# Post-norm with one power, router products ahead of scale and shift, and an earlier turn of the last row maxima

**Profiler page.** The page is one execution under the profiler, slowest core; times in us unless marked ns, Lnnn a source line. Parts: engine busy times, 40 slices in busy tenths (PEclk is TensorE's granted clock), DMA queues, the critical chain, the costliest instruction groups (busy, mean ns, idle before and its releaser), DMA issues.

```text
span 654.2 us, 12800 instructions
## 1 busy us (share of the span) xinstructions
PE 569.8 (87%) x4565; PEld 460.5 (70%) x4566; DVE 301.5 (46%) x612; ACT 211.8 (32%) x343; POOL 302.3 (46%) x432
## 2 busy tenths in 40 slices
PE   2878999999999979883136999999999999999993
PEld 2755566666666645442125999999999999999992
DVE  7445486888777886331794222322222223222210
ACT  2522354766556654441101221122122112211220
POOL 3384354577575630354073344444444444444422
PEclk9987799999999998886567999999999999999998
DMA  8500000010110100109981122122212222222221
GB/s 224 170 2 1 3 3 3 3 35 4 34 35 3 36 31 7 34 5 403 364 265 33 25 42 40 32 33 40 40 32 32 40 40 32 35 37 40 32 24 16
DMA packets 27090, 37.71 MB, mean 58 GB/s; under 512 B 2712, under 2 KB 22960, under 8 KB 27056
## 3 DMA queue, kind: packets, MB, share of 16 engines
q1 hardware_dynamic: 18400, 25.25, 11.5%
q0 software_dynamic: 7680, 10.49, 10.0%
q10 hardware_dynamic: 976, 1.51, 0.9%
HBM read 27.39 MB, written 9.58 MB: 57 GB/s over the span
## 4 chain that ended last, share of the span: by engine, by line
PE 79%; DVE 9%; POOL 4%; issue 3%; ACT 2%; DMA 1%; SPq 1%; POOLq 0%; DVEq 0%; ACTq 0%
PE m_ps L1238 24%; PE s_ps L1238 22%; PE o_ps L1238 17%; PE st_ps L1238 13%; DVE mx L942 2%; PE o_ps L1541 1%; DVE vals L1178 1%; DVE ohp L1180 1%; DMA xin<-x 1%; PE m_ps L1394 1%; ACT xt L698 1%; SPq L413 1%; PE m_ps L1340 1%; DMA xg<-xn_rows,g_idx 0%; PE m_ps L1349 0%
## 5 line engine op out<-in xcount | busy, mean ns | idle before, releaser
L660 POOL DMA_INDIRECT out<-yb,s_idx x40 | 75.6, 1890 | 101.2 <-DVE yb L1219 99.7
L942 DVE TENSOR_REDUCE mx<-s_ps 128x4 f32<-128x1024 f32 x64 | 77.9, 1218 | 60.5 <-PE s_ps L1238 60.4
L753 ACT ACTIVATE pt<-st_ps 128x1024 f32<-128x1024 f32 x64 | 65.5, 1024 | 70.9 <-PE st_ps L1238 70.8
L1238 PE MATMUL s_ps<-kr,qm 32*128 32x256 f32 x512 | 79.2, 430 | 10.3 <-DVE mx L942 10.3
L1238 PEld LDWEIGHTS s_ps<-xgt,w1c 128*128 128x128 f32 x640 | 76.3, 196 | 1.9 <-ACT xgt L851 0.9
L1238 PE MATMUL s_ps<-xgt,w1c 128*128 128x128 f32 x640 | 76.6, 279 | 0.5 <-ACT xgt L851 0.5
L1238 PE MATMUL st_ps<-qm,km 32*128 32x256 f32 x512 | 75.2, 412 | 1.9 <-ACT pt L753 1.9
L1238 PEld LDWEIGHTS st_ps<-xgt,w1c 128*128 128x128 f32 x640 | 74.5, 192 | 2.0 <-ACT xgt L851 1.0
L1238 PE MATMUL st_ps<-xgt,w1c 128*128 128x128 f32 x640 | 74.8, 275 | 0.7 <-ACT xgt L851 0.7
L1238 PE MATMUL o_ps<-w_sb,ht 128*128 x320 | 72.4, 379 | 0.0
L1238 PE MATMUL m_ps<-w_sb,ht 128*128 x320 | 72.4, 379 | 0.0
(11 more groups left out here) (247 smaller groups left out, 813.7 us busy)
## 6 DMA issues: line engine op xcount, KB each, us to landing
w_sb<-w SPq DMA_DIRECT2D x16, 1024.0 KB, 11.9
out<-h SPq DMA_DIRECT2D x8, 256.0 KB, 2.5
xn_rows<-xn SPq DMA_DIRECT2D x8, 256.0 KB, 2.6
xin<-x SPq DMA_DIRECT2D x8, 128.0 KB, 4.6
xin<-x ACTq DMA_DIRECT2D x8, 128.0 KB, 5.9
wq_raw<-w_qkv SPq DMA_DIRECT2D x1, 768.0 KB, 6.6
xg<-xn_rows,g_idx POOLq DMA_INDIRECT x40, 2.8
out<-yb,s_idx POOLq DMA_INDIRECT x40, 4.1
```

Source lines behind the costliest of these rows:

```text
L660: pool.indirect_dma_start(out[:, :], bass.IndirectOffsetOnAxis(s_idx[:, par, :], 0), yb[:, par, :], None, compute_op=ALU.add).then_inc(y_a ...
L753: act.activation(pt[:, n % 4, :, :, :].rearrange("p r t q -> p (r t q)"), st_ps[:, :], ACT.Exp, scale=1.0 / HD ** 0.5).then_inc(exp_done, 1)
L942: dve.tensor_reduce(out=mx[:, i % 2, :, col0:col0 + 2], in_=s_ps[:, :].rearrange("p (r t k) -> p t r k", r=2, t=2), op=ALU.max, axis=AX.X) ...
L1238: return pe.matmul(out_, lhs, rhs, start=start, stop=stop)
```

**Old kernel.**

| what | value |
|---|---|
| time, median of 3 | 653.43 us (651.87 to 656.19) |
| profiled execution: its own time, its span | 656.02 us, 654.2 us |
| TensorE busy | 569.8 us, 87% of the span |
| VectorE, ScalarE, GpSimd busy | 301.5, 211.8, 302.3 us |
| chain that ended last | PE 79%, DVE 9%, POOL 4%, issue 3%, ACT 2% |
| mean granted clock of TensorE | 0.928 of full speed |

**Reference program.**

```python
h = tokens @ W;  out = (h - mu) * rsqrt(var + 1e-5) * gamma      # token norm
h = cat(cls_tok, out)
h = h + attention(layernorm(h))
x = layernorm(h)                                                  # var + 1e-5
xn = (x - mean(x)) * rsqrt(var(x) + 1e-5) * gamma + beta          # second norm of the pair
logits = xn @ router_w.T
probs = softmax(logits / 1.5);  w, idx = top_k(probs, 2)
out = x + sum_e wdense[e] * (silu(xn @ W1[e]) @ W2[e])
return h + out
```

**Modification.** In the second norm of the pair the variance of the first norm's output is worked out in closed form: from var, the scale is (var * (1 + eps) + eps * eps) ^ -0.5. The token norm does the same with two variances. The scale of the base (the sum of the residuals) has a semaphore of its own. The router reads the vectors before gamma and beta; gamma is multiplied into the router weights, and beta's product is added when the logits are copied. The transpose of the vectors moves from step s = 3 to s = 2, the router product from 5 to 3, its copy on VectorE from 6 to 4, the scale and shift on GpSimd from 1 to 3. The products of the class token move two steps later each. In M_ORDER the router product now stands between "xnt" and "mx".

```diff
             if s == 2:
-                uses += [("k", i + 1)]
+                uses += [("k", i + 1), ("xnt", i - 3)]
             if s == 3:
-                uses += [("xnt", i - 3)]
+                uses += [("lg", i - 3)]
             if s == 4:
                 uses += [("mx", i, 0), ("op", i - 2)]
-            if s == 5:
-                uses += [("lg", i - 3)]
...
             if i == B - 1:
-                uses += {5: [("c_turn",)], 7: [("c_pv",)]}.get(s, [])
+                uses += {5: [("c_turn",)]}.get(s, [])
             if i == B:
-                uses += {1: [("c_sel",)], 3: [("c_op",)]}.get(s, [])
+                uses += {1: [("c_pv",)], 3: [("c_sel",)], 5: [("c_op",)]}.get(s, [])
             if i == B + 1:
-                uses += {0: [("c_xnt",)], 2: [("c_lg",)]}.get(s, [])
+                uses += {1: [("c_xnt",)], 3: [("c_lg",)]}.get(s, [])
...
 # token_norm (GpSimd)
+                step.done(pool.tensor_scalar(v2, mv[:, 0, par, :, 1], EPS, EPS * EPS, ALU.mult, ALU.add))
                 step.done(power(r1, mv[:, 0, par, :, 1]))
-                step.done(pool.tensor_tensor(out=v2, in0=r1, in1=r1, op=ALU.mult))
                 pool.wait_ge(g_stats, j + 1)
-                step.done(pool.tensor_tensor(out=v2, in0=mv[:, 1, par, :, 1], in1=v2, op=ALU.mult))
-                step.done(power(v2, v2))
-                step.done(pool.tensor_tensor(out=s2, in0=v2, in1=r1, op=ALU.mult))
+                step.done(pool.tensor_tensor(out=v2, in0=mv[:, 1, par, :, 1], in1=v2, op=ALU.add))
+                step.done(pool.tensor_tensor(out=s2, in0=v2, in1=mhalf[:, :], op=ALU.pow))
...
 # post_norm_ (GpSimd)
+                step.done(pool.tensor_scalar(sx, var, 1.0 + EPS, EPS * EPS, ALU.mult, ALU.add))
+                step.done(pool.tensor_tensor(out=sx, in0=sx, in1=mhalf[0:p, 0:n], op=ALU.pow))
+                step.done(pool.tensor_scalar(nm, mu, -1.0, None, ALU.mult))
+                pool.tensor_tensor(out=nx, in0=nm, in1=sx, op=ALU.mult).then_inc(ready, 1)
                 step.done(power(r, var))
-                step.done(pool.tensor_tensor(out=v2, in0=var, in1=r, op=ALU.mult))
-                step.done(pool.tensor_tensor(out=v2, in0=v2, in1=r, op=ALU.mult))
-                step.done(power(v2, v2))
-                step.done(pool.tensor_scalar(nm, mu, -1.0, None, ALU.mult))
-                step.done(pool.tensor_tensor(out=sx, in0=v2, in1=r, op=ALU.mult))
-                step.done(pool.tensor_tensor(out=nx, in0=nm, in1=sx, op=ALU.mult))
                 step.done(pool.tensor_tensor(out=nb, in0=nm, in1=r, op=ALU.mult))
-                pool.tensor_scalar(br, r, 1.0, None, ALU.add).then_inc(ready, 1)
+                pool.tensor_scalar(br, r, 1.0, None, ALU.add).then_inc(base, 1)
...
 # copy_lgt (VectorE)
-                dve.tensor_copy(lgt[:, 2 * i:2 * i + 2, :], m[:, 0:2 * E].rearrange("p (t e) -> p t e", t=2)).then_inc(free, 1)
+                dve.tensor_tensor(out=lgt[:, 2 * i:2 * i + 2, :], in0=m[:, 0:2 * E].rearrange("p (t e) -> p t e", t=2),
+                                  in1=r_shift[:, :].unsqueeze(1).to_broadcast([P, 2, E]), op=ALU.add).then_inc(free, 1)
...
 # VectorE's steps; "if s == 4: join_max(i, 0), stats_g(i + 2)" stands ahead of this
-                if s == 6:
-                    if has(i - 2):
-                        stats_h1(i - 2)
-                    if has(i - 3):
-                        copy_lgt(i - 3)
+                if s == 4 and has(i - 3):
+                    copy_lgt(i - 3)
+                if s == 6 and has(i - 2):
+                    stats_h1(i - 2)
...
 # turn_xn (TensorE)
-                pe.wait_ge(xn_ready, i + 1)
                 for t in range(2):
+                    pe.wait_ge(u2_ready, 2 * i + t + 1)
...
 # TensorE's steps
                 if s == 2 and has(i + 1):
                     project(i + 1, "k")
+                if s == 2 and has(i - 3):
+                    turn_xn(i - 3)
                 if s == 3 and has(i - 3):
-                    turn_xn(i - 3)
+                    logits(i - 3)
                 if s == 4:
                     if has(i):
                         turn_max(i, 0)
                     if has(i - 2):
                         out_project(i - 2)
-                if s == 5 and has(i - 3):
-                    logits(i - 3)
```

More of the change, by code:

```diff
@@ L162, in vit_block @@
         r_t = keep.add("r_t", [P, KC, E])
+        r_turn = keep.add("r_turn", [P, KC, E])
+        r_shift = keep.add("r_shift", [P, E])
         mhalf = keep.add("mhalf", [P, 2])
@@ L321, in vit_block @@
             sem("st_full"), sem("exp_done"), sem("pv_done"), sem("o_turned"), sem("oc_ready"))
-        h1_stats, post_norm, u2_ready, base_ready, xn_ready = (
-            sem("h1_stats"), sem("post_norm"), sem("u2_ready"), sem("base_ready"), sem("xn_ready"))
+        h1_stats, post_norm, post_base, u2_ready, base_ready, xn_ready = (
+            sem("h1_stats"), sem("post_norm"), sem("post_base"), sem("u2_ready"), sem("base_ready"), sem("xn_ready"))
         xn_out, base_out = [sem("xn_out0"), sem("xn_out1")], [sem("base_out0"), sem("base_out1")]
@@ L326, in vit_block @@
         c_prob, c_exp = sem("c_prob"), sem("c_exp")
-        ch_stats, c_post, cu2_ready, cbase_ready, cxn_ready = (
-            sem("ch_stats"), sem("c_post"), sem("cu2_ready"), sem("cbase_ready"), sem("cxn_ready"))
+        ch_stats, c_post, c_base, cu2_ready, cbase_ready, cxn_ready = (
+            sem("ch_stats"), sem("c_post"), sem("c_base"), sem("cu2_ready"), sem("cbase_ready"), sem("cxn_ready"))
         ro_d, ex_ready, mask_ready, rank_ready, oh_ready, wp_ready, wv_ready, list_ready, route_done = (
@@ L565, in rotate, with post_norm_ @@
                                    op=ALU.add).then_inc(ready, 1)
-            def post_norm_(stats, t, p, n, ready):
+            def post_norm_(stats, t, p, n, ready, base):
                 mu, var = stats
-                r, v2, sx, nx, br, nb, nm = (t[0:p, m, 0:n] for m in range(7))
-                step.done(power(r, var))
-                step.done(pool.tensor_tensor(out=v2, in0=var, in1=r, op=ALU.mult))
-                step.done(pool.tensor_tensor(out=v2, in0=v2, in1=r, op=ALU.mult))
-                step.done(power(v2, v2))
-                step.done(pool.tensor_scalar(nm, mu, -1.0, None, ALU.mult))
-                step.done(pool.tensor_tensor(out=sx, in0=v2, in1=r, op=ALU.mult))
-                step.done(pool.tensor_tensor(out=nx, in0=nm, in1=sx, op=ALU.mult))
+                r, sx, nx, br, nb, nm = (t[0:p, m, 0:n] for m in (0, 2, 3, 4, 5, 6))
+                step.done(pool.tensor_scalar(sx, var, 1.0 + EPS, EPS * EPS, ALU.mult, ALU.add))
+                step.done(pool.tensor_tensor(out=sx, in0=sx, in1=mhalf[0:p, 0:n], op=ALU.pow))
+                step.done(pool.tensor_scalar(nm, mu, -1.0, None, ALU.mult))
+                pool.tensor_tensor(out=nx, in0=nm, in1=sx, op=ALU.mult).then_inc(ready, 1)
+                step.done(power(r, var))
                 step.done(pool.tensor_tensor(out=nb, in0=nm, in1=r, op=ALU.mult))
-                pool.tensor_scalar(br, r, 1.0, None, ALU.add).then_inc(ready, 1)
+                pool.tensor_scalar(br, r, 1.0, None, ALU.add).then_inc(base, 1)
             def post(i):
                 pool.wait_ge(h1_stats, i + 1)
-                post_norm_((mv[:, 2, i % 2, :, 0], mv[:, 2, i % 2, :, 1]), rp[:, i % 2], P, 2, post_norm)
+                post_norm_((mv[:, 2, i % 2, :, 0], mv[:, 2, i % 2, :, 1]), rp[:, i % 2], P, 2, post_norm, post_base)
             def scale_xn(i):
-                pool.wait_ge(u2_ready, 2 * i + 2)
+                _, full, _, n = m_of("xnt", i)
+                pool.wait_ge(full, n + 1)
                 tile = xn[:, i % 2, :, :]
@@ L609, in _ @@
                 i, s = divmod(k, 8)
-                if s == 1 and has(i - 3):
+                if s == 3 and has(i - 3):
                     scale_xn(i - 3)
@@ L623, in _ @@
                     residual(i + 2)
-                if i == B and s == 5:
+                if i == B and s == 7:
                     pool.wait_ge(ch_stats, 1)
-                    post_norm_((mv[0:B, 3, 1, 0:1, 0], mv[0:B, 3, 1, 0:1, 1]), rp[:, 2], B, 1, c_post)
-                if i == B and s == 7:
-                    pool.wait_ge(cu2_ready, 1)
+                    post_norm_((mv[0:B, 3, 1, 0:1, 0], mv[0:B, 3, 1, 0:1, 1]), rp[:, 2], B, 1, c_post, c_base)
+                if i == B + 1 and s == 3:
+                    _, full, _, n = m_of("c_xnt")
+                    pool.wait_ge(full, n + 1)
                     step.done(pool.tensor_tensor(out=xnc[:, :], in0=xnc[:, :], in1=gam_f[0:B, :], op=ALU.mult))
@@ L768, in make_base @@
             def make_base(i):
+                act.wait_ge(post_base, i + 1)
                 for t in range(2):
@@ L793, in _ @@
                     copy_u(i + 2)
-                if s == 4 and has(i - 3):
+                if s == 3 and has(i - 3):
                     copy_xnt(i - 3)
@@ L828, in _ @@
```

(49 more changed lines are left out.)

**Estimate beforehand.** TensorE was taken to bound attention up to the last images, then the small-operation chain to the router. Waits of 15.8 us less 6.5 gained made it 9.3 us slower, plus a little for the clock: 663 us, range 655 to 671.

**After the run.** New time over old: 1.0252, so slower.

The changed kernel takes 669.44 us (median of 4 runs, 668.0 to 670.61), the kernel before 652.65 us (4 runs, 650.08 to 656.19). The ratio is 1.0252, with a 95% interval of 1.0198 to 1.0307: it is slower, by 2.5%, and the lower end of the interval is just under 2%.

What follows compares the result with a forecast made beforehand.

Steps and rivals of the forecast that it cites:

- the router product's wait for kr: Attention, s = 3: TensorE's router product waits 1.2 us for the bank of k, which VectorE frees with its product for kr.
- the output projection's wait: Attention, s = 4: projection waits for VectorE's copy of the router product, 2.6 us behind statistics of g; image 7 about 1.6.
- The sum: Both bank waits over images 3 to 7: 11.4 us in images 3 to 5, about 2.8 and 1.6 after, 15.8 us.
- the way to the other side: TensorE in attention: its modelled busy time has slack hiding both waits, only gains stay, 647 us; no separate chance given.
- the clock: TensorE in attention: the granted clock may drop in the gaps left by the waits; a little added, no figure given.
- The saving behind the last statistics: Small-operation chain from attention to the router: fewer operations and earlier transposes save 2.4, 2.8 and 0.5 us, 5.7 us.
- The two token norms at the start: Start of the kernel: the changed token norms save perhaps 0.8 us.
- moving the class token's products only reorders work: Attention: moving the class products only reorders work there; no gain or loss was counted.

**Why the prediction was right in direction and cause, and wrong in the size of two terms.**

The changed kernel is 16.8 us slower (669.44 against 652.65 us), and the main cause is the place of the router product. In the fixed order of the two small-product banks it came to stand so that it waits for VectorE's kr, and the output projection waits for VectorE's copy of it; behind these waits TensorE also ran at a lower clock. With that product and its copy alone put back, the kernel took 638.56 us, 31 us less than the changed one. With the product, its copy and the transpose ahead of it alone moved in the kernel before, it took 679.97 us, 4.1% more than before. With the product left early but VectorE made to free both banks in time, an image took 27.9 us instead of 34.3, and the kernel 646.74 us.

- The prediction named both waits. For the router product's wait for kr it gave 1.2 us, and it was 1.1, four times, 4.5 us in all. For the output projection's wait it gave 2.6 us where VectorE has statistics to make ahead of the copy, and 1.6 where not; it was 2.3 at most and 9.5 us over five. The sum was put at 15.8 us and is 14.0. The way to read it: find the reader of the use two places earlier in the bank order, and add up what its engine has to do before that read.
- That TensorE's busy time might hide the waits, the way to the other side, did not happen: each full image has 3.5 to 3.7 us of idle time where it had none.
- The term that was sized wrong most is the clock. The prediction added "a little" for a granted clock that may drop. In images 3 to 6 the clock is 0.85 to 0.90 instead of 1.00, and TensorE is busy 118.3 us for work that took 105.7: 12.6 us more, about as much as the idle time (13.6 us more). Together they are the 26.15 us that these images lost. Removing only the longer wait left a wait of 1.1 us, a clock of 0.94 and 30.7 us for an image; removing both gave 1.00 and 27.9 us.
- The saving behind the last statistics was put at 5.7 us, and the stretch it was read from gives 5.7 us. But only 2.4 us of it reach the stage's end: the last output projection got behind the router product of the image before, which waits for a copy on ScalarE, and ScalarE also makes the base ahead of the last copy. The sum had left out what stands ahead of that projection. With the router product put back that projection starts 1.8 us sooner, and the stage is 4.2 us shorter than before.
- The two token norms at the start were given 0.8 us, and the first scores begin 0.7 us earlier. Nearly all the rest of the 8.2 us that the changed trace shows at the start is a higher clock (0.88 against 0.68 after the first scores). The kernel before took 37.0 us for that stretch in two traces, but the same instructions took 33.7 us in a kernel that differs from it only later, so this gain is not shown to be the change's.
- That moving the class token's products only reorders work is not borne out as it stands: with the router product put back, image 7 takes 43.51 us instead of 50.04, at a clock of 0.96 instead of 0.86. (The last two of the class token's products moved by one step, the others by two.) Which of the moves there brings these 6.5 us was not tested. In the changed kernel only 1.4 us of them are seen; it has one more wait for the router's copy there, of 1.4 us, and a clock of 0.89.

The forecast of 663 us was therefore too low, and that 669 us lies near it is in part luck. In the two traces the images 3 to 6 lost 26.15 us, where 14.2 us had been summed for them; against that stand 12.1 us of gains in place of 6.5, of which 7.5 are the clock at the start. The rest of the change is good: without the early product it makes the kernel 2.2% faster than before (ratio 0.9781, 0.9692 to 0.987).

The Trainium skill, in "TensorE: Matmul & The Clock Gate", section "A second HAM failure mode: psum-queue depth-cycling", tells of a bfloat16 kernel in which micro-idles between groups of products, from cycling through PSUM banks, make the clock go back and forth between its two levels; the images here, at 0.85 to 0.95 with bank waits and at 1.00 without, agree. In the same page of the Trainium skill, the section "HAM oscillation — how this bites in real kernels" shows the lower clock behind waits for DMA of about 3 to 5 us; here waits of 1.1 us already had it behind them, though a single one of 1.24 us elsewhere had not.

**What to carry to other kernels.**

Where several products share banks in a fixed order, moving one product changes whose reader each neighbour waits for: write down, for each use, which engine frees the bank two places earlier and what that engine does first. A wait on a TensorE that was fully busy should be priced with the slower products that may follow it; in images 3 to 6 they nearly doubled it. Moving the reader's small copy ahead of its long work takes such a wait away without undoing the change, and gave 17 us here. But look at what the longer work then holds up: moving VectorE's rotation ahead of its maximum as well cost 4 us in two images that had no router product, and putting the product back was still the fastest (638.56 us).

**What the runs showed of the hardware that was not expected.**

With only the router product's wait left, a single TensorE wait of 1.11 us was followed, some 1.5 us after its end, by three to four us at the lower of the two levels (1.2 against 2.4 GHz): pairs of score products at 0.64 instead of 0.38 us, the projection at 2.87 instead of 1.89 us. With only the projection's wait left, 2.32 us long, the projection behind it took 3.12 us in image 3 and 3.78 us, twice its time, in image 4. Yet with both bank waits gone, a wait of 1.24 us for a maximum in image 2 was followed by pairs at 0.38 us and a projection of 1.89 us. And in image 7 of the changed kernel a wait of 1.40 us for the router's copy had a projection of 1.99 us behind it, 0.1 us above its time at full speed. So the length of the wait alone does not decide it; what does was not tried.

The start of one and the same program ran at 0.68 in two traces, and the same instructions in a program that differs only later at 0.75. The stretch differed by 3.3 us, a fifth of what the change did to the time: a gain of a few microseconds there is not to be believed from one pair of traces.
